# Row statistics on ScalarE in a first and a third time mixing and in a decay stage, with the residual summed in PSUM and a centred projection

## What was changed

In L0x, VectorE's addition to `X` also gives the row sum (`accum_out`), GpSimd turns it into the mean, and ScalarE gives the sum of squared deviations (`deviate`) in place of VectorE's `bn_stats`. In L2x, TensorE puts `X` into PSUM by a product with the identity (`begin_x`) and adds the turned result to it by a product with `turner`, the identity times the gate, in place of the transpose; ScalarE copies the sum back to `X` with its row sum (`keep_x`) and takes the squares; VectorE keeps `bn_stats` for the last two tiles only, and forms the denominator before the second scan. In L2f, the loads and the constants of L3x and L3r are prepared, and the projection is centred by its own mean (`bmean`), so that the mean of each row of `Y` is known from the row's old statistics. In L3x, eight PSUM tiles hold the spread projection and VectorE reads them there; ScalarE takes the squares of `Y` and, behind the addition to `X`, the mean and squares of the new rows; the loops are unrolled, the roots come in two halves, and `bn_stats` is left for the last tile.

```diff
+    own = True
+    if own:
+        rowsum, part = ph.sb("rowsum", [P, NT]), ph.sb("part", [P, 1])
+        dev = [ph.sb(f"dev{j}", [P, D], BF16) for j in range(1 if first else TB)]
+        part_made, mean_ready, dev_ready = ph.sem("part"), ph.sem("mean"), ph.sem("dev")
+    if not first:
+        turner = ph.sb("turner", [P, P])
+        turner_made = ph.sem("turner")
...
         def turn_back(b):
             pe.wait_ge(y_ready, b + 1)
             for j in range(TB):
+                if b and first:
+                    pe.wait_ge(x_ready, TB * (b - 1) + j + 1)
+                for c in range(DC):
+                    if first:
+                        last = pe.transpose(y_ps[j][:, c, :], y[:, c, j * P:(j + 1) * P], ident[:, :])
+                    else:
+                        last = pe.matmul(y_ps[j][:, c, :], lhsT=y[:, c, j * P:(j + 1) * P], rhs=turner[:, :],
+                                         start=False, stop=(c == DC - 1))
+                last.then_inc(yT_ready, 1)
+
+        def begin_x(b):
+            for j in range(TB):
                 if b:
                     pe.wait_ge(x_ready, TB * (b - 1) + j + 1)
-                for c in range(DC):
-                    last = pe.transpose(y_ps[j][:, c, :], y[:, c, j * P:(j + 1) * P], ident[:, :])
-                last.then_inc(yT_ready, 1)
+                pe.matmul(y_ps[j][:, :, :].rearrange("p c n -> p (c n)"), lhsT=ident[:, :], rhs=X[:, TB * b + j, :],
+                          start=True, stop=False)
 
         def project_k(b, j):
             if j == 0:
...
                 if i:
                     add_up(i - 1, 1)
             else:
+                if not i:
+                    pe.wait_ge(turner_made, 1)
                 if i:
                     turn_back(i - 1)
                 if i + 2 < B:
                     turn(i + 2)
-                for e in range(EU * i, EU * (i + 1)):
+                for e in range(EU * i, EU * i + 2):
+                    turn_rows(e)
+                begin_x(i)
+                for e in range(EU * i + 2, EU * (i + 1)):
                     turn_rows(e)
         if first:
             add_up(B - 1, 0)
...
+
+        def keep_x(b):
+            for j in range(TB):
+                t = TB * b + j
+                act.wait_ge(yT_ready, t + 1)
+                whole = y_ps[j][:, :, :].rearrange("p c n -> p (c n)")
+                if b < B - 1:
+                    act.activation(X[:, t, :], whole, ACT.Copy, accum_out=rowsum[:, t:t + 1]).then_inc(x_ready, 1)
+                else:
+                    act.activation(X[:, t, :], whole, ACT.Copy).then_inc(x_ready, 1)
+
+        def deviate(b):
+            act.wait_ge(mean_ready, b + 1)
+            for j in range(TB):
+                t = TB * b + j
+                if t >= len(dev):
+                    act.wait_ge(dev_ready, t + 1 - len(dev))
+                act.activation(dev[j % len(dev)][:, :], X[:, t, :], ACT.Square, scale=-1.0, bias=stats[:, t, 1:2],
+                               accum_out=stats[:, t, 2:3]).then_inc(dev_ready, 1)
 
         def keep_rows(e):
...
             if not first:
                 for e in range(EU * i, EU * i + 2):
                     keep_rows(e)
+                if i:
+                    keep_x(i - 1)
             invert(i)
             if i + 1 < B:
                 first_column(i + 1)
@@ -516,9 +564,15 @@
             else:
                 for e in range(EU * i + 2, EU * (i + 1)):
                     keep_rows(e)
+            if own and i:
+                deviate(i - 1)
         if first:
             for k in range(2):
                 keep(B - 1, k)
+        else:
+            keep_x(B - 1)
+        if own and first:
+            deviate(B - 1)
...
+        if own:
+            pool.memset(part[:, :], 1.0 / D).then_inc(part_made, 1)
+            pool.wait_ge(part_made, 1)
+            for b in range(B if first else B - 1):
+                pool.wait_ge(x_ready, TB * (b + 1))
+                ts = slice(TB * b, TB * (b + 1))
+                pool.tensor_tensor(stats[:, ts, 1:5:3], rowsum[:, ts].unsqueeze(2).to_broadcast([P, TB, 2]),
+                                   part[:, 0:1].unsqueeze(2).to_broadcast([P, TB, 2]), ALU.mult).then_inc(mean_ready, 1)
...
+            if own:
+                dve.memset(stats[:, sl, 5:6], 0.0)
...
@@ -585,6 +649,13 @@
                 last = dve.tensor_tensor_scan(q[:, c, 1:T], a[:, c:c + 1].to_broadcast([P, T - 1]), ek[b % 2][:, c, 0:T - 1],
                                               0.0, ALU.mult, ALU.add)
             last.then_inc(q_ready, 1)
+            if not first:
+                dve.wait_ge(q_ready, b + 1)
+                if b:
+                    dve.wait_ge(y_ready, b)
+                for c in range(DC):
+                    last = dve.scalar_tensor_tensor(den[:, c, :], ek[b % 2][:, c, :], eu[:, c:c + 1], q[:, c, :], ALU.mult, ALU.add)
+                last.then_inc(den_ready, 1)
...
         def ratio(b):
             h = b % 2
-            dve.wait_ge(q_ready, b + 1)
-            if b:
-                dve.wait_ge(y_ready, b)
             if first:
+                dve.wait_ge(q_ready, b + 1)
+                if b:
+                    dve.wait_ge(y_ready, b)
                 dve.wait_ge(E_ready, b + 1)
                 dve.tensor_tensor(den[:, :, :], E[h][:, :, :], q[:, :, :], ALU.add).then_inc(den_ready, 1)
                 dve.wait_ge(den_ready, b + 1)
                 dve.tensor_tensor(E[h][:, :, :], E[h][:, :, :], V[b % 3][:, :, :], ALU.mult).then_inc(EV_ready, 1)
-            else:
-                for c in range(DC):
-                    last = dve.scalar_tensor_tensor(den[:, c, :], ek[h][:, c, :], eu[:, c:c + 1], q[:, c, :], ALU.mult, ALU.add)
-                last.then_inc(den_ready, 1)
...
                 dve.scalar_tensor_tensor(X[:, t, :], y_ps[j][:, :, :].rearrange("p c n -> p (c n)"),
-                                         ntg[:, 0:1], X[:, t, :], ALU.mult, ALU.add).then_inc(x_ready, 1)
-            for j in range(TB):
-                t = TB * b + j
-                dve.wait_ge(x_ready, t + 1)
-                dve.bn_stats(stats[:, t, :], X[:, t, :])
+                                         ntg[:, 0:1], X[:, t, :], ALU.mult, ALU.add, accum_out=rowsum[:, t:t + 1]).then_inc(x_ready, 1)
...
-            dve.tensor_scalar(ntg[:, 0:1], tg[:, gate:gate + 1], -1.0, None, ALU.mult).then_inc(step, 1)
-            at = row_group(0, 1)
+            dve.tensor_scalar(turner[:, :], ident[:, :], tg[:, gate:gate + 1], -1.0, ALU.mult, ALU.mult).then_inc(turner_made, 1)
+            at = row_group(0, 0)
...
@@ -689,7 +752,7 @@
             if first:
                 context(i, 0)
             ratio(i)
-            if i:
+            if first and i:
                 add_to_x(i - 1)
             if first:
                 if 1 < i + 1 < NG:
@@ -698,7 +761,12 @@
             if i + 1 < B:
                 value(i + 1)
             invert(i)
-        add_to_x(B - 1)
+        if first:
+            add_to_x(B - 1)
+        else:
+            for t in range(NT - TB, NT):
+                dve.wait_ge(x_ready, t + 1)
+                dve.bn_stats(stats[:, t, :], X[:, t, :])
 
     ph.end()
 
...
     @block.sync
@@ -1705,17 +1775,30 @@
         sp.dma_start(W[:, :, 0:EI], A["L2_ffn_downT"].rearrange("(c p) n -> p c n", p=P)).then_inc(w_in, 16)
         sp.dma_start(W[:, :, EI:EI + E], A["L2_ffn_routerT"].rearrange("(c p) n -> p c n", p=P)).then_inc(w_in, 16)
         sp.dma_start(up[:, :], A["L2_ffn_up"]).then_inc(w_in, 16)
+        sp.dma_start(bo[:, :], A["L3_xattn_b_out"].partition_broadcast(B)).then_inc(v_in, 16)
+        sp.dma_start(gamma[:, :], A["L3_xattn_gamma"].partition_broadcast(P)).then_inc(v_in, 16)
+        sp.dma_start(beta[:, :], A["L3_xattn_beta"].partition_broadcast(P)).then_inc(v_in, 16)
+        sp.dma_start(Wq[:, :, :], A["L3_ffn_Wq"].rearrange("(c p) n -> p c n", p=P)).then_inc(route_in, 16)
+        sp.wait_ge(Kd_zero, 1)
+        for j in range(2):
+            sp.dma_start(Kd[j * 64:(j + 1) * 64, :, j * P:(j + 1) * P],
+                         A["L3_ffn_keys"][j].rearrange("d h k -> d h k")).then_inc(route_in, 16)
+        sp.wait_ge(route_in, 48)
 
     @block.gpsimd
     def _(pool):
         pool.iota(FI[:, :], pattern=[[-1, E]], base=E, channel_multiplier=0, allow_small_or_imprecise_dtypes=True).then_inc(iota_made, 1)
+        pool.memset(Kd[:, :, :], 0.0).then_inc(Kd_zero, 1)
+        pool.memset(sel[:, :, :], 0.0).then_inc(sel_made, 1)
+        pool.wait_ge(sel_made, 1)
+        pool.affine_select(out=sel[:, :, :], in_=sel[:, :, :], compare_op=ALU.not_equal, fill=1.0, base=0,
+                           pattern=[[-1, B], [0, P]], channel_multiplier=1).then_inc(sel_made, 1)
+        pool.wait_ge(sel_made, 2)
...
-        pe.wait_ge(w_in, 48)
-
...
         turn(0)
+        pe.wait_ge(w_in, 48)
         with pe.Fori(0, NP - 1) as i:
...
+        link = linker(dve, chain)
+        dve.wait_ge(v_in, 48)
```

(167 more changed lines are left out.)

## What the kernel has to compute

```python
def _layernorm(x, axis=-1, eps=1e-05):
    m = jnp.mean(x, axis=axis, keepdims=True)
    v = jnp.var(x, axis=axis, keepdims=True)
    return (x - m) / jnp.sqrt(v + eps)

# time mixing (k = layernorm(x), v = ctx_2048), for each step t of 256:
#   y_t = (e1 * p + e2 * v_t) / (e1 * q + e2);  p, q decay and take up k_t, v_t

def _L3_xattn_ref(Z, kv, decay, W_in, b_in, W_out, b_out, gamma, beta):
    ...
    proj = jnp.einsum('btd,ed->bte', states, W_out) + b_out
    summary = jnp.mean(proj, axis=1, keepdims=True)      # (B, 1, D)
    y = Z + summary
    mu = jnp.mean(y, axis=-1, keepdims=True)
    var = jnp.mean((y - mu) ** 2, axis=-1, keepdims=True)
    return (y - mu) / jnp.sqrt(var + LN_EPS) * gamma + beta

x = x + jnp.tanh(g_xattn[0]) * _L0_xattn_ref(8, 256, 512, w0, u0, _layernorm(x), ctx_2048)
...
x = x + jnp.tanh(g_xattn[2]) * _L2_xattn_ref(8, 256, 512, w2, u2, _layernorm(x), ctx_2048)
x = x + jnp.tanh(g_ffn[2]) * _L2_ffn_ref(_layernorm(x), router_w, down_w, up_w)
x = x + jnp.tanh(g_xattn[3]) * _L3_xattn_ref(_layernorm(x), ctx_2048, decay, ..., gamma, beta)
...
```

## The kernel as it stood

| what | us |
|---|---|
| median of 3 runs (lowest, highest) | 1796.15 (1795.19, 1797.02) |
| the profiled execution's own time | 1790.92 |
| its span in the profile | 1789.2 |
| VectorE busy in the span | 1458.7 (82%) |
| TensorE busy | 1348.1 (75%) |
| ScalarE busy | 896.8 (50%) |
| GpSimd busy | 542.9 (30%) |

### Profiler output for the unedited kernel

The page is one execution under the profiler, slowest core; times in us unless marked ns, Lnnn a source line. Parts: engine busy times, 40 slices in busy tenths (PEclk is TensorE's granted clock), DMA queues, the critical chain, the costliest instruction groups (busy, mean ns, idle before and its releaser), DMA issues. The chain is left out here.

```text
span 1789.2 us, 23878 instructions
## 1 busy us (share of the span) xinstructions
PE 1348.1 (75%) x6518; PEld 1004.2 (56%) x6518; DVE 1458.7 (82%) x3195; ACT 896.8 (50%) x1808; POOL 542.9 (30%) x560
## 2 busy tenths in 40 slices
PE   4899368877999566344670695279999899998888
PEld 2444124435887432343520685268888788877776
DVE  5999769976877378799489699797999889988785
ACT  3477646643332450543420342238888788843343
POOL 0000024532110014000023022304777567766541
PEclk8899779998999757565875898699999999999999
DMA  5230020000000400454010010406889798898875
GB/s 209 88 121 12 0 77 1 0 0 1 1 1 1 143 1 1 150 176 145 12 42 0 24 48 1 123 0 186 249 250 243 208 269 262 247 257 247 240 232 157
DMA packets 92285, 197.92 MB, mean 111 GB/s; under 512 B 16040, under 2 KB 25384, under 8 KB 91312
## 3 DMA queue, kind: packets, MB, share of 16 engines
q0 software_dynamic: 27120, 91.25, 18.5%
q1 hardware_dynamic: 65088, 105.82, 18.0%
HBM read 181.30 MB, written 15.73 MB: 110 GB/s over the span
## 5 line engine op out<-in xcount | busy, mean ns | idle before, releaser
L2279 POOL DMA_INDIRECT L3f_gd<-rows,idx x160 | 188.3, 1177 | 202.7 <-DVE L3f_gd L2508 179.1
L2279 POOL DMA_INDIRECT L3f_gu<-in_L_ffn_e_up,idx x160 | 167.1, 1044 | 71.2 <-issue 47.2
L2347 PE MATMUL L3f_o_ps<-L3f_euh,L3f_ath 128*128 128x512 f32 x352 | 146.5, 416 | 19.3 <-DVE L3f_atl L2489 19.2
L2335 PE MATMUL L3f_h_ps<-L3f_xh,L3f_edh 128*128 128x512 f32 (+1 forms) x384 | 144.6, 377 | 8.3 <-DVE L3f_xl L2494 8.3
L2319 PE MATMUL L3f_g_ps<-L3f_oh 128*128 128x128 f32 x704 | 97.6, 283 | 62.0 <-DVE L3f_oh L2476 62.0
L2335 PE MATMUL L3f_h_ps<-L3f_xh,L3f_edl 128*128 128x512 f32 (+1 forms) x384 | 144.2, 375 | 0.0
L2335 PE MATMUL L3f_h_ps<-L3f_xl,L3f_edh 128*128 128x512 f32 (+1 forms) x384 | 144.1, 375 | 0.0
L958 POOL TENSOR_TENSOR wgu<-L0f_hid,magic 128x1408 bf16<-128x1408 f32 x16 | 45.2, 2824 | 315.3 <-DVE L0f_hid L1029 315.3
L2347 PE MATMUL L3f_o_ps<-L3f_eul,L3f_ath 128*128 128x512 f32 x352 | 138.6, 394 | 0.0
L2347 PE MATMUL L3f_o_ps<-L3f_euh,L3f_atl 128*128 128x512 f32 x352 | 138.5, 394 | 0.0
L2319 PEld LDWEIGHTS L3f_g_ps<-L3f_oh 128*128 128x128 f32 x704 | 91.4, 195 | 72.5 <-issue 68.0
(11 more groups left out here) (530 smaller groups left out, 3685.7 us busy)
## 6 DMA issues: line engine op xcount, KB each, us to landing
L3f_eu<-in_L_ffn_e_up SPq DMA_DIRECT2D x96, 256.0 KB, 4.7
L3f_ed<-in_L_ffn_e_down SPq DMA_DIRECT2D x96, 256.0 KB, 4.5
L2x_ed<-in_L_ffn_e_down SPq DMA_DIRECT2D x32, 256.0 KB, 3.4
rows<-L2x_eo SPq DMA_DIRECT2D x32, 256.0 KB, 2.2
wgu<-in_L_ffn_w_gate_upT SPq DMA_DIRECT2D x4, 1408.0 KB, 8.1
X<-in_x SPq DMA_DIRECT2D x4, 1024.0 KB, 10.3
L0x_V<-in_ctxT SPq DMA_DIRECT2D x8, 512.0 KB, 3.9
L1f_C<-in_ctx SPq DMA_DIRECT2D x2, 2048.0 KB, 13.1
```

The costliest lines, as they stand in the source:

```text
L2279: pool.indirect_dma_start(buf[j % ND][:, :], None, table, bass.IndirectOffsetOnAxis(ap=idx[:, j:j + 1], axis=0)).then_inc(sem[j % ND], 16)
L2335: last = pe.matmul(h_ps[h][:, 0:cols], lhsT=w[h][:, c, :], rhs=x[:, c, 0:cols], start=(c == 0 and m == 0), stop=(c == DC - 1 and m == 2))
L2347: last = pe.matmul(o_ps[a][:, :], lhsT=w[h][:, a * P:(a + 1) * P], rhs=x[h][:, :], start=False, stop=False)
```

## Expected

VectorE was taken to bound all three changed stages. L0x 7.5, L2x 13 and L3x 28 us, less 1 us in L2f, sum to 47.5 us: predicted 1749 us, 8 in 10 between 1737 and 1763.

## Measured

Run time went down by 1.6%.

The changed kernel took 1766.47 us (median of 4 runs, 1765.77 to 1766.88) against 1796.38 us; the ratio is 0.9839 (95% interval 0.9827 to 0.9851). That is 29.9 us faster, where 47.5 us had been forecast, with a range that began at 33 us.

A forecast was written before the change was run, and what follows sets the result against it.

The forecast's parts named there:

- First time mixing: L0x: eight pairs of row statistics, 1.2 us each, leave VectorE; 7.5 us counted of 9.6 us.
- the trailing squares: End of L0x: the last squares trail the last addition; with TensorE at 86%, 7.5 us counted instead of 9.6 us.
- Decay stage and its preparation: L3x and L2f: 28 us won in L3x, while L2f gains nothing and may lose 1 us.
- the late load: L3x: the late load of the bias and what hangs on it, 2.85 and 1.18 us, give 4 us.
- the first loop: L3x: addition falls from 2.45 to near 1.3 us a pair by reading PSUM, statistics go; about 17 us.
- the second loop: L3x: this loop loses 1.2 us a pair, 9 us in all.
- the preparation: L2f: new small operations fall into a wait, so no gain; GpSimd's fills may cost 1 us.
- GpSimd's run of additions: L3x: GpSimd running into the later loop takes back 3 us.
- the row chain: L3x: the second chain of row operations gives about 1 us.
- Third time mixing: L2x: 2.5 us of addition and statistics leave each of eight batches; waits eat part, 13 us counted of 20 us.
- The way to end slower: L2x: TensorE stays at 1.2 GHz, its chain through ScalarE stretches a batch past 22 us; costs 56 us, gives 1802 us.

## Afterwards

### Why the prediction was wrong

The change makes the kernel 29.9 us faster, 1796.38 to 1766.47 us, because VectorE's list gets shorter in the decay stage and in the third time mixing: with both time mixings put back and only the decay stage and its preparation changed, the kernel was already 23.5 us faster (1772.23 against 1795.71 us), and the third time mixing adds 9.4 us in the traces (136.11 to 126.71 us). The first time mixing takes time back: with it alone put back the first reduction behind it came at 203.31 us, against 208.80 us with the change and 202.75 us before. The forecast was 47.5 us, and the 23 us by which the traces' 24.5 us fall short of it lie in three terms of its sum.

- **First time mixing, forecast 7.5 us faster, measured 6.05 us slower in the traces: the largest miss.** The step that failed was to count the busy time that VectorE loses as time won. In a steady batch 1.2 us leave its list and the batch gets 0.44 us shorter (18.70 against 19.14 us), for VectorE then waits 0.63 us for an operand (`se`) that ScalarE, in its order of work, makes only after VectorE's own weighted sum has released it. Only where VectorE takes the statistics of later rows at this place, and so has other work there, were the 1.2 us won (24.70 to 23.55 us, second batch). That VectorE was busy for 132.62 of 140 us did not mean that it alone set the pace: the statistics had filled a wait.

  At the end of the stage the trailing squares were counted as a small cost, but ScalarE's list had been last there even before (194.8 us against 194.4 us on VectorE). One pair of squares, 1.67 us with the reading of the sums, went in front of its last two copies and one pair behind them; together with TensorE's clock, the stage's last instruction came 5.7 us later. With the last batch's statistics left to VectorE and the other pair moved into a wait between the copies, the stretch from the last addition to the next stage fell from 15.31 to 11.66 us (before: 10.91 us), and the next stage's first reduction came at 200.30 us, 2.45 us earlier than before the change.

  A further 2.18 and 1.68 us in two batches are TensorE at 1.2 GHz in a part of its products: eight of them took 6.64 and 5.40 us at granted clocks of 0.55 and 0.68, against 3.70 us at 1.00 in the kernel with the shortened end; a second trace of the same code shows it as well (6.42 and 5.40 us). By stretches, the 6.05 us are 1.42 us ahead of the first batch's addition (61.80 against 60.38 us; why is not shown), 0.23 us from there to the last batch's, where shorter batches and the lower clock nearly cancel, and 4.40 us behind it.

- **Decay stage and its preparation, forecast 27 us, measured 21.15 us in the traces.** The parts that were read from single durations held: the late load 4.9 us (4 forecast), the first loop 27.5 to 11.5 us, so 16.0 us (17 forecast), the second loop 7.5 us (9 forecast), and the preparation lost 1.1 us (1 forecast). The term that was mis-sized is GpSimd's run of additions: 3 us had been allowed in the second loop, and it was one wait of 9.00 us of a 128x8 operation in front of that loop; the row chain there, from which 1 us was to be won, got 6.1 us longer with it (3.87 to 9.95 us). The mechanism was seen in the rows of before, where the additions of two tiles took 2.45 instead of 1.41 us beside GpSimd, and the first small operation of that row chain 1.16 instead of 0.17 us; what was missed is that a faster first loop hands GpSimd its work sooner than it can do it (1.23 us an addition against 0.68 us of VectorE), so that a queue is left when VectorE comes back to SBUF. Without those additions the operation took 0.16 us and the stage 39.79 instead of 48.62 us.

  The Trainium skill, "SBUF — State Buffer", section "Who interferes with whom", says that a VectorE instruction with two inputs in SBUF contends with a GpSimd instruction that reads SBUF, that `tensor_scalar` can too when it runs in a two-port mode, and that one with at most one SBUF input outside the two-port modes does not. This case agrees: 0.68 us an addition with the second input in PSUM, and 9.00 us for the `tensor_scalar`. Of the length of the wait the same page of the Trainium skill says, in its section "Summary: rules for kernel authors", that the one that comes second is blocked until the first finishes; here one instruction was held through about seven of GpSimd's additions (8.97 us from 933.20 to 942.17 us, at 1.23 us each), and the measurement decides.

- **Third time mixing, forecast 13 us, measured 9.4 us in the traces.** The mechanism was right: 2.5 us of addition and statistics leave each batch of 15.05 us, and TensorE, ScalarE and the table's loads nearly keep up; TensorE's granted clock was 0.82 in a batch in which it was busy for 9.18 of 13 us, where it had been 0.61 with 7.21 of 15 us. Two kernels that differ in this stage alone, both with the decay stage changed and the first time mixing as before, took 135.98 and 126.59 us for it. The term that was mis-sized is what is lost again of the 20 us that eight batches would give: 7 us forecast, 10.6 us measured. Three small things stand behind it, as the rows show. A batch is 13.1 us at best and not 12.5 us, as operations that follow their own producer directly now wait for it (0.20 us at `ev`, about 0.1 us at each scan). Some batches wait for ScalarE's inverse, 1.21 us at worst. And the end, from VectorE's last ratio to the next stage, got 0.96 us longer (6.94 against 5.98 us), as the last rows pass through ScalarE before their statistics (waits of 2.80 and 0.78 us).

- **The way to end slower**, a batch of the third time mixing beyond 22 us, did not come near: the longest was 14.4 us. The 1802 us given for it do not follow from the forecast's own terms: with 34.5 us won elsewhere and 56 us lost there it is 1796.15 - 34.5 + 56 = 1818 us.

### What to carry to other kernels

Before counting an instruction's removal as time won, follow the next wait on the same engine: if what comes behind it hangs on another engine, the instruction may only have filled that wait. Work moved to an engine with spare busy time still costs where that engine is last at a stage's end; leave the last batch as it was, or put the moved work into a wait. When one loop gets faster, ask which other engine's queue it fills, and which of its own later operations that queue can hold up.

### What the runs showed of the hardware

- A VectorE operation on 128x8 numbers in SBUF can wait out a whole run of GpSimd's additions (9.00 us), or the operations can take turns with them (1.08 to 1.19 us each): both forms were seen for the same code of the decay stage, the first in the changed kernel and in the one with the shortened end of L0x (8.98 us), the second in the two kernels that had L0x as before. The stage took 48.62 and 48.61 us in the first form, 47.05 and 47.00 us in the second and 39.79 us without the additions; which form comes was not settled.
- TensorE's clock fell to the lower level, 1.2 GHz, in two places of L0x in the changed kernel's trace (granted clock 0.55 from 91.1 to 97.8 us and 0.68 from 168.1 to 173.5 us). The lines below, TensorE of before and of after, are the same eight products in the same batch, the second of these places:

```profile
168.13 3.70 PE L309 MATMUL L0x_vp_ps<-L0x_W,L0x_V 128*128 128x512 f32 x8 [2.46 <-ACT L0x_sv L445]
```

```profile
168.09 5.40 PE L331 MATMUL L0x_vp_ps<-L0x_W,L0x_V 128*128 128x512 f32 x8 [2.02 <-ACT L0x_sv L491]
```

TensorE had stood idle for 2.46 us ahead of the first and for 2.02 us ahead of the second, which took 5.40 instead of 3.70 us; so the idle time just ahead does not by itself tell which is slowed. The slowing came in both traces with the changed L0x and not in the one whose end of L0x was shortened (3.70 us behind 2.02 us), although these eight products come ahead of that edit. In the kernel before, the first of the two places was slow as well (5.13 us for the eight products, granted clock 0.72 from 92.0 to 97.2 us), but VectorE did not have to wait for it. What sets it off was not settled.
